# Cross-attention on one Trainium2 core: from rounds to turns of two rounds

## The chip, the core and the metric

The kernel runs on one core of a Trainium2 chip. A core has five engines with a queue of instructions each: PE multiplies matrices, DVE (vector), ACT (scalar) and POOL (GpSimd) work element by element, SP starts transfers. An engine takes its instructions strictly in the order in which the program lists them, and an instruction may wait on semaphores that another engine raises. PE reads SBUF and writes PSUM, which has eight banks of 512 fp32 columns; DVE and ACT reach both memories, POOL only SBUF.

The metric is the device time of one execution in microseconds (us), lower is better. PE is granted its full clock over the whole span (1.00 in every stretch below, the 2.4 GHz level).

## The reference, cut to what matters

Two layers of gated cross-attention and feed-forward on `x` (16, 128, 128) with a context of 96 channels. The change touches the second cross-attention: 16 heads of 64 channels, 128 queries and 128 keys per batch element, and one extra "null" key in front of them.

```python
x = layer_norm(x, g_norm)
q = x @ Wq;  k, v = split(context @ Wkv)           # 16 heads of 64
nk, nv = null_kv                                   # one more key and value, the same for all
k = concat([nk, k]);  v = concat([nv, v])
sim = (q * s) @ (k * s).T                          # (b, h, 128, 129)
attn = softmax(where(full_mask, sim, -max))        # the mask is all ones
out = layer_norm((attn @ v) @ Wout, g_out)
x = x + tanh(g_xattn[1]) * out
...
x = x + tanh(g_ffn[1]) * ffn_int8(layernorm(x))    # needs a maximum over all of x
```

The kernel takes `nk` off every key and `nv` off every value in the projections. A softmax does not change when a number is added to all scores of a row, so the null key's score becomes 0, and `nv` is added back after the product with the values.

## The kernel before

All of it is one block of hand-written instruction lists. A first stage (0 to about 108 us) does the first layer, the setup of the weights and the projections of keys and values. The attention follows, then a feed-forward network on 8-bit values, with two global maxima.

The attention is cut into **steps**: a step is one batch element and four heads (128 queries x 4 x 128 keys), 64 in all (`NS`). Two steps make a **round** (two batch elements, the same four heads; `NR` is 32), four rounds make a **pair** of batch elements (`RPP` is 4). A step goes through these stations:

- PE: scores, four matmuls of 64 x 128 by 64 x 129 (line 1191). The 129th key column is zero, so that its logit is the null key's 0; the keys lie in SBUF in rows of 129 columns (`K1`).
- DVE: row maxima, negated (line 1977), one reduction of 128 x 4 x 129 per step.
- ACT: four exponentials of 128 x 129 with the maximum as bias; each is followed by an instruction that reads out the sum of the row, here into spare columns of PSUM (line 990).
- DVE: denominator and its reciprocal (lines 1986 and 1990), two tiny operations. The null column is subtracted there once per masked key, counted in `masked`.
- POOL: division by it (line 574).
- PE: four transposes (line 1064) into bank 4, DVE copies them to SBUF (line 1971, `PTs`, two buffers).
- PE: product with the values (line 1497), both steps of a round into bank 5; ACT copies it with the null value as bias (line 970, `oT`, one buffer).
- PE: product with `Wout`, summed over the four rounds of a pair (line 1511, bank 7); ACT copies the sum to SBUF (line 976). DVE and POOL then normalise, add to `x` and begin the next norm.
- PE also projects the queries of a later pair once a round, six matmuls in split fp32r (lines 1068 to 1070, bank 6), which ACT copies (line 981).

Scores of a step take two banks at 258 columns each, so a round fills banks 0 to 3. Round m of the lists holds scores and maxima of round m, exponentials, denominators and divisions of m-1, transposes and values of m-2, and `Wout` of m-3. On PE a round reads: transposes of one step, queries, `Wout`, transposes of the other step, `Wout`, values, scores. On DVE: copy, denominator, copy, denominator, some work of the pair, both maxima.

Semaphores that matter: scores wait for the denominator of the step two before (`den_done`), the transposes for the division (`p_ready`) and, as bank 4 is the only one, for the copy of the step before (`pt_out`).

## Time and profile before

| | us |
|---|---|
| median of 3 runs (316.18, 318.48, 318.10) | 318.1 |
| the profiled execution, its own time | 316.18 |
| its span, first to last instruction | 314.3 |
| first scores to the statistics of the last output (113.37 to 271.70) | 158.33 |

In that span PE is busy for 92%, DVE for 77%, ACT for 74%, POOL for 51%. "Busy" is from start to recorded end of an instruction; matmuls overlap in the pipeline, so a busy PE says little of how fast it goes. The chain that ended last lies on PE for 72%. The timeline lists instructions in order of time, merged where alike; behind a row in brackets stands the idle time before it and who ended it. In a merged row the first number is the start of the first instruction and the second the time to the end of the last. Each fp32 matmul of full precision shows as two instructions, so 16 rows of scores are 8 matmuls; a transpose shows as one.

### The profile page before, as it was taken

What the parts mean: (1) busy time and instruction counts of PE and PEld (TensorE: products, weight loads), DVE (VectorE), ACT (ScalarE), POOL (GpSimd) and SP (SyncE); (2) the same over time, 40 slices, a digit from 0 to 9 for tenths busy, and PEclk for the clock granted to TensorE, in tenths of its full rate; (3) what the DMA queues carried; (4) which work ended last, traced back from release to release, by engine and by line L of the source; (5) the groups of instructions that cost most, each with busy time, mean ns of one, the idle gap of its engine ahead of it and who ended that gap; (6) DMA issues with size and microseconds to landing.
All of it is one profiled execution on the core that took longest, in us unless ns stands there. A gap on an engine that the chain in (4) does not pass through costs nothing.

```text
span 314.3 us, 7704 instructions
## 1 busy us (share of the span) xinstructions
PE 288.2 (92%) x2594; PEld 235.7 (75%) x2594; DVE 242.5 (77%) x726; ACT 231.4 (74%) x780; POOL 161.3 (51%) x230
## 2 busy tenths in 40 slices
PE   7688999999999869999999999999999998977765
PEld 6567768686776658889899898898998877742455
DVE  3798999999977427677787787877877878658875
ACT  2777596969899677787787877878878767429290
POOL 2124617243543115556969789686766855553200
PEclk9999999999999999999999999999999999999999
DMA  5841010002020000000000000000000000000004
GB/s 155 198 118 27 1 27 1 0 3 67 3 67 1 2 0 0 2 3 3 2 1 2 2 1 3 2 2 4 1 2 2 1 2 1 2 2 0 1 2 133
DMA packets 11478, 6.67 MB, mean 21 GB/s; under 512 B 3824, under 2 KB 10992, under 8 KB 11440
## 3 DMA queue, kind: packets, MB, share of 16 engines
q1 hardware_dynamic: 10560, 5.99, 6.9%
q8 instruction: 21, 0.34, 0.5%
q10 hardware_dynamic: 880, 0.20, 0.3%
q14 instruction: 17, 0.14, 0.1%
HBM read 5.14 MB, written 1.05 MB: 20 GB/s over the span
## 4 chain that ended last, share of the span: by engine, by line
PE 72%; DVE 11%; ACT 8%; issue 3%; DMA 2%; SPq 2%; POOL 1%; ACTq 0%; DVEq 0%
PE psum L1064 16%; PE psum L1191 10%; PE psum L1497 10%; PE psum L1511 9%; PE psum L1068 7%; PE psum L1070 6%; PE psum L1069 6%; DMA KT<-in_L_ffn_w_down 2%; ACT work L1055 2%; DVE hgm L2150 2%; DVE nmx L1977 2%; SPq L387 2%; PE psum L1598 1%; DVE work L1971 1%; PE psum L1288 1%
## 5 line engine op out<-in xcount | busy, mean ns | idle before, releaser
L990 ACT ACTIVATE work<-psum,nmx 128x129 f32<-128x129 f32 x256 | 83.4, 420 | 22.8 <-DVE nmx L1977 22.8
L574 POOL TENSOR_TENSOR work<-work,rden 128x512 f32<-128x512 f32 x63 | 65.7, 1042 | 46.8 <-DVE rden L1990 46.2
L1064 PE MATMUL psum<-ident,work 128*128 128x128 f32 (+2 forms) x376 | 58.8, 282 | 3.7 <-DVE work L1971 2.6
L1977 DVE TENSOR_REDUCE nmx<-psum 128x4 f32<-128x516 f32 x64 | 41.6, 689 | 25.6 <-PE psum L1191 25.4
L990 ACT ACTIVATION_READ_ACCUMULATOR work<-psum,nmx 128x1 f32 x256 | 58.9, 230 | 0.0
L1068 PE MATMUL psum<-split 97*128 97x512 f32 (+1 forms) x128 | 52.0, 406 | 1.5 <-issue 0.8
L1064 PEld LDWEIGHTS psum<-ident,work 128*128 128x128 f32 (+2 forms) x376 | 41.1, 142 | 13.5 <-issue 3.6
L1971 DVE COPY work<-psum 128x512 f32<-128x512 f32 x63 | 43.2, 686 | 4.1 <-PE psum L1064 0.3
L1070 PE MATMUL psum<-split 97*128 97x512 f32 (+1 forms) x128 | 43.3, 338 | 0.0
L1069 PE MATMUL psum<-split 97*128 97x512 f32 (+1 forms) x128 | 43.2, 338 | 0.0
L1191 PE MATMUL psum<-KT,work 64*128 64x129 f32 x512 | 37.5, 285 | 2.5 <-DVE den L1986 1.8
L1511 PE MATMUL psum<-work 128*128 128x128 f32 x256 | 38.7, 275 | 0.1
L1191 PEld LDWEIGHTS psum<-KT,work 64*128 64x128 f32 x512 | 31.2, 187 | 8.2 <-issue 3.8
L1497 PE MATMUL psum<-work,V 128*64 128x128 f32 x512 | 35.2, 279 | 0.2 <-DVE work L1971 0.2
L1511 PEld LDWEIGHTS psum<-work 128*128 128x128 f32 x256 | 33.6, 191 | 0.4 <-ACT work L1017 0.4
L1068 PEld LDWEIGHTS psum<-split 97*128 97x128 f32 (+1 forms) x128 | 24.3, 190 | 8.9 <-ACT KT L729 2.8
L1497 PEld LDWEIGHTS psum<-work,V 128*64 128x64 f32 x512 | 27.3, 136 | 4.3 <-DVE work L1971 0.4
L970 ACT ACTIVATE work<-psum,nv_col 128x512 f32<-128x512 f32 x31 | 21.3, 687 | 8.9 <-PE psum L1497 8.8
L1070 PEld LDWEIGHTS psum<-split 97*128 97x128 f32 (+1 forms) x128 | 24.1, 188 | 2.9
L740 ACT ACTIVATE V<-psum 128x512 f32<-128x512 f32 x32 | 19.0, 599 | 9.3 <-PE psum L1070 8.3
L1069 PEld LDWEIGHTS psum<-split 97*128 97x128 f32 (+1 forms) x128 | 24.4, 191 | 0.7
L981 ACT ACTIVATE work<-psum 128x512 f32<-128x512 f32 x28 | 21.0, 750 | 0.0
(196 smaller groups left out, 532.2 us busy)
## 6 DMA issues: line engine op xcount, KB each, us to landing
KT<-in_L_xattn_Wkv SPq DMA_DIRECT2D x2, 384.0 KB, 4.5
X<-in_x SPq DMA_DIRECT2D x1, 768.0 KB, 5.6
out_x<-X SPq DMA_DIRECT2D x3, 256.0 KB, 2.6
work<-in_ctx SPq DMA_DIRECT2D x3, 192.0 KB, 2.4
work<-in_L_xattn_Wq SPq DMA_DIRECT2D x1, 512.0 KB, 3.6
work<-in_L_xattn_Wout SPq DMA_DIRECT2D x1, 512.0 KB, 4.1
X<-in_x SPq DMA_DIRECT2D x1, 256.0 KB, 3.3
KT<-in_L_ffn_w_gate SPq DMA_DIRECT2D x1, 256.0 KB, 5.7
```

Source lines behind the costliest of these rows:

```text
L574: pool.tensor_tensor(sx_[:, :, 0:S], sx_[:, :, 0:S], bcast(rden[n % 2][:, :], S), ALU.mult).then_inc(p_ready.sem, 1)
L970: act.activation(oT, bank[5], ACT.Identity, bias=nv_col[:, 0:1]).then_inc(ot_out.sem, 1)
L990: ins = act.activation(Sx[n % 4][:, j, :], psum[:, here, (j // 2) * K1:(j // 2 + 1) * K1], ACT.Exp, bias=nmx[n % 2][:, j:j + 1], accum_out ...
L1064: return pe.transpose(dst, src, ident[0:m, 0:m])
L1068: pe.matmul(dst, a_hi, b_hi, start=True, stop=False)
L1069: pe.matmul(dst, a_hi, b_lo, start=False, stop=False)
L1070: return pe.matmul(dst, a_lo, b_hi, start=False, stop=True)
L1191: ins = pe.matmul(bank[2 * (n % 2) + j % 2][:, (j // 2) * K1:(j // 2 + 1) * K1], qT[rows, 2 * hg + j // 2, (b % 2) * S:(b % 2 + 1) * S], K ...
L1497: ins = pe.matmul(bank[5 if n < NS - 1 else 0][rows, at:at + S], V[:, b, HPU * hg + j, :], PTs[n % 2][:, j * S:(j + 1) * S], start=True, s ...
L1511: ins = pe.matmul(bank[7][:, h * D:(h + 1) * D], oT[:, at:at + S], wo[:, 2 * hg + j, :], start=(hg == 0 and h == 0 and j == 0), stop=(hg = ...
L1971: dve.tensor_copy(PTs[n % 2], bank[4]).then_inc(pt_out.sem, 1)
L1977: dve.tensor_reduce(nmx[n % 2][:, :].rearrange("p (c a) -> p c a", a=2), sim, AX_X, ALU.max, negate=True).then_inc(max_done.sem, 1)
```

## The change

- Scores lose the 129th column. A step now takes 2 x 128 columns of two banks, so a round fills exactly two banks, and four banks hold two rounds.
- The null logit is handled apart. DVE takes the maxima of a whole round in one reduction of 128 x 8 x 128 (line 2023 of the new kernel), and a second small operation takes the minimum of the negated maximum and 0 (line 2025). ACT computes the exponential of that, one instruction of 128 x 8 per round (line 1000); the denominator adds it `masked` times, where `masked` is now one minus the number of masked keys. The row sums go to SBUF (`key_sum`).
- The lists are written in **turns** of two rounds (`NT` is 16). Within a turn PE does transposes of a round, queries, `Wout` of a round, transposes, queries, `Wout`, then the values of both rounds, then the scores of both rounds.
- Transposes and values share banks 4 and 5: the transposes of a round fill both (one step each), DVE copies them out, the other round's transposes follow, and then the values of the two rounds land there. Bank 6 stays with the queries, bank 7 with `Wout`.
- There are now five buffers for the exponentials, four for the transposed ones, two for `oT`. They fit because the split value weights lie in their own buffers, freed before the attention (`late` takes their place).
- Transposes of an even round wait for the copies of values that last used the bank (`ot_out`); those of an odd round, for the copy of the step two before. Values wait for the copies that empty their bank. Scores wait for the exponentials of the round two before (`exp_done`), no more for denominators.
- The pair's later work (statistics, norms, residual) keeps its operations and moves by one to four rounds; the last two pairs' outputs are finished by DVE after the loop, not by POOL for the last but one.
- POOL's fill of the null key column is gone.

The core of the diff, in the order of the file: constants, then POOL (`normalise`), ACT (`exponents` and its loop), PE (`scores`, `p_transposes` and the loop), DVE (`maxima` and the loop):

```diff
-        T_LAG, WO_LAG = 2, 3
-        Y_AT = 6
+        NT = NR // 2
+        Y_AT, Y_STATS_AT, Y_AGGR_AT, RSTD_Y_AT, X3_AT = 9, 10, 11, 11, 12
+        X_STATS_AT, X_AGGR_AT, RSTD_X_AT, XN4_AT, GM_AT = 13, 14, 14, 15, 17
+        SPLIT_AT = 4
...
+            for M in range(NT + 1):
+                for k in range(2):
+                    for n in range(4 * (M - 1) + 2 * k, 4 * (M - 1) + 2 * k + 2):
+                        if 0 <= n < NS - 1:
+                            normalise(n)
+                    pair_work(2 * M + k)
...
             def exponents(n):
-                act.wait_ge(max_done.sem, max_done.at(n + 1))
-                if n >= 4:
-                    act.wait_ge(pt_done.sem, pt_done.at(n - 3))
+                r, h = divmod(n, 2)
+                act.wait_ge(max_done.sem, max_done.at(r + 1))
+                if h == 0:
+                    act.activation(null_exp[r % 2][:, :], nmx[r % 2][:, :], ACT.Exp)
+                if n >= 5:
+                    act.wait_ge(pt_done.sem, pt_done.at(n - 4))
...
+            for M in range(NT + 1):
+                for k in range(2):
+                    n = 4 * (M - 1)
+                    if n >= 0:
+                        exponents(n + k)
+                    if q_round(2 * M + k):
+                        q_round_evac(*q_round(2 * M + k))
+                if M >= 1:
+                    exponents(n + 2)
+                    exponents(n + 3)
+                for r in (2 * M - 4, 2 * M - 3):
+                    if in_rounds(r):
+                        o_evac(r)
...
             def scores(n):
-                if n >= 2:
-                    pe.wait_ge(den_done.sem, den_done.at(n - 1))
+                r, h = divmod(n, 2)
+                if r >= 2:
+                    pe.wait_ge(exp_done.sem, exp_done.at(2 * r - 2))
...
             def p_transposes(n):
+                elif r % 2 == 1:
+                    pe.wait_ge(pt_out.sem, pt_out.at(n - 1))
+                elif r >= 2:
+                    pe.wait_ge(ot_out.sem, ot_out.at(r - 1 + h))
...
+            for M in range(NT + 1):
+                both(round_transposes, 2 * M - 4)
+                queries(2 * M)
+                both(out_proj, 2 * M - 6)
+                both(round_transposes, 2 * M - 3)
+                queries(2 * M + 1)
+                both(out_proj, 2 * M - 5)
+                if M == NT:
+                    p_transposes(NS - 4)
+                both(round_values, 2 * M - 4)
+                both(round_values, 2 * M - 3)
+                both(round_scores, 2 * M)
+                both(round_scores, 2 * M + 1)
+            p_transposes(NS - 3)
             p_transposes(NS - 2)
+            both(out_proj, NR - 4)
             p_transposes(NS - 1)
+            both(out_proj, NR - 3)
+            both(round_values, NR - 2)
+            both(round_values, NR - 1)
+            both(out_proj, NR - 2)
+            both(out_proj, NR - 1)
...
+            def maxima(r):
+                dve.wait_ge(sim_done.sem, sim_done.at(2 * r + 2))
+                sim = psum[:, 2 * (r % 2):2 * (r % 2) + 2, :].rearrange("p a (k t) -> p (a k) t", t=S)
+                dve.tensor_reduce(rmx[r % 2][:, :], sim, AX_X, ALU.max, negate=True).then_inc(round_max.sem, 1)
+                dve.wait_ge(round_max.sem, round_max.at(r + 1))
+                dve.tensor_scalar(nmx[r % 2][:, :], rmx[r % 2][:, :], 0.0, None, ALU.min).then_inc(max_done.sem, 1)
...
+            for M in range(NT + 1):
+                old, new = 4 * (M - 2), 4 * (M - 1)
+                if old >= 0:
+                    p_evac(old)
+                    p_evac(old + 1)
+                if new >= 0:
+                    denominators(new)
+                if old >= 0:
+                    p_evac(old + 2)
+                if new >= 0:
+                    denominators(new + 1)
+                if old >= 0:
+                    p_evac(old + 3)
+                if M == NT:
+                    p_evac(NS - 4)
+                pair_work(2 * M)
+                if new >= 0:
+                    denominators(new + 2)
+                pair_work(2 * M + 1)
+                if new >= 0:
+                    denominators(new + 3)
+                if M < NT:
+                    maxima(2 * M)
+                    maxima(2 * M + 1)
+            last_normalise()
+            p_evac(NS - 3)
+            p_evac(NS - 2)
+            x_aggregate(NPAIR - 3)
+            y_statistics(NPAIR - 2)
...
```

How this moves instructions is seen at two places. First DVE in the middle of the attention: before, one round and the start of the next (line 1977 is the maxima, 1971 the copy of transposes, 1986 and 1990 denominator and reciprocal, 2043 statistics of `x`):

```order
L1977 TENSOR_REDUCE nmx<-psum 128x4 [waits sim_done] x2
L1971 COPY work<-psum 128x512 [waits ot_done,pt_done]
L1986 SCALAR_TENSOR_TENSOR den<-work,masked,psum 128x4 [waits p_ready,exp_done]
L1990 RECIPROCAL rden<-den 128x4 [waits den_done]
L1971 COPY work<-psum 128x512 [waits ot_done,pt_done]
L1986 SCALAR_TENSOR_TENSOR den<-work,masked,psum 128x4 [waits p_ready,exp_done]
L1990 RECIPROCAL rden<-den 128x4 [waits den_done]
L2043 BN_STATS stx<-X 128x6 [waits x3_done]
L2043 BN_STATS stx<-X 128x6
L1977 TENSOR_REDUCE nmx<-psum 128x4 [waits sim_done] x2
L1971 COPY work<-psum 128x512 [waits ot_done,pt_done]
```

Now, a turn from its maxima to the next ones (line 2023 is the reduction, 2025 the minimum with 0, 2016 the copy, 2038 and 2042 denominator and reciprocal):

```order
L2023 TENSOR_REDUCE rmx<-psum 128x8 [waits sim_done]
L2025 TENSOR_SCALAR nmx<-rmx 128x8 [waits round_max]
L2023 TENSOR_REDUCE rmx<-psum 128x8 [waits sim_done]
L2025 TENSOR_SCALAR nmx<-rmx 128x8 [waits round_max]
L2016 COPY work<-psum 128x512 [waits ot_done,pt_done] x2
L2038 SCALAR_TENSOR_TENSOR den<-null_exp,masked,key_sum 128x2x2 [waits p_ready,exp_done]
L2042 RECIPROCAL rden<-den 128x4 [waits den_done]
L2016 COPY late<-psum 128x512 [waits ot_done,pt_done]
L2038 SCALAR_TENSOR_TENSOR den<-null_exp,masked,key_sum 128x2x2 [waits p_ready,exp_done]
L2042 RECIPROCAL rden<-den 128x4 [waits den_done]
L2016 COPY late<-psum 128x512 [waits ot_done,pt_done]
...
L2038 SCALAR_TENSOR_TENSOR den<-null_exp,masked,key_sum 128x2x2 [waits p_ready,exp_done]
L2042 RECIPROCAL rden<-den 128x4 [waits den_done]
```

Before, each copy of transposes came after two reductions of one round; now the copies of a turn stand behind the reductions of two rounds, each with its minimum, and two of the four denominators come after the last copy.

Second PE. Before, one round from its transposes to the next scores (line 1064 transposes, 1068 to 1070 queries, 1511 `Wout`, 1497 values, 1191 scores):

```order
L1064 MATMUL psum<-ident,work 128x128 x4
L1068 MATMUL psum<-split 128x256
L1069 MATMUL psum<-split 128x256
L1070 MATMUL psum<-split 128x256
...
L1511 MATMUL psum<-work 128x128 x2
L1064 MATMUL psum<-ident,work 128x128 x4
L1511 MATMUL psum<-work 128x128 x2
L1497 MATMUL psum<-work,V 64x128 x8
L1191 MATMUL psum<-KT,work 128x129 x8
```

Now, the second half of a turn: the second round's transposes (line 1074), queries (1078 to 1080), `Wout` (1539), the values of both rounds (1523) and the scores of both (1202):

```order
L1074 MATMUL psum<-ident,work 128x128 x8
L1078 MATMUL psum<-split 128x256
L1079 MATMUL psum<-split 128x256
L1080 MATMUL psum<-split 128x256
...
L1539 MATMUL psum<-work,late 128x128 x4
L1523 MATMUL psum<-work,V 64x128 x8
L1523 MATMUL psum<-late,V 64x128 x8
L1202 MATMUL psum<-KT,work 128x128 x16
```

The other half, ahead of this, is the same transposes, queries and `Wout` once more. So two rounds now hold the groups transposes, queries, `Wout`, transposes, queries, `Wout`, values, scores, where they held each of these seven groups twice.

## Rows read from the trace of the kernel before

**Rows 1.** The page: busy times, and the chain that ended last by engine.

```profile
PE 288.2 (92%) x2594; PEld 235.7 (75%) x2594; DVE 242.5 (77%) x726; ACT 231.4 (74%) x780; POOL 161.3 (51%) x230
...
PE 72%; DVE 11%; ACT 8%; issue 3%; DMA 2%; SPq 2%; POOL 1%; ACTq 0%; DVEq 0%
```

**Rows 2.** Windows: length, busy (instructions) of PE, PEld, DVE, ACT, POOL; PEclk, DMA.

```profile
122.11:242.95 120.84, 120.84 (x1352) 109.03 (x1350) 93.74 (x257) 98.34 (x456) 86.76 (x119) 1.00 0.01 2
242.95:262.29 19.34, 17.51 (x200) 15.32 (x198) 15.38 (x44) 14.23 (x70) 13.09 (x17) 1.00 0.01 1
262.29:271.70 9.41, 8.66 (x92) 7.42 (x91) 6.09 (x17) 6.34 (x22) 6.74 (x10) 1.00 0.01 3
113.37:122.11 8.74, 6.60 (x68) 5.26 (x69) 5.36 (x14) 6.36 (x34) 4.42 (x6) 1.00 0.00 0
```

**Rows 3.** Timeline of PE, a round with queries: start, us, line, operation.

```profile
160.78 1.16 PE L1191 MATMUL psum<-KT,work 64*128 64x129 f32 x16
161.87 0.66 PE L1064 MATMUL psum<-ident,work 128*128 128x128 f32 x4
162.28 0.36 PE L1068 MATMUL psum<-split 128*128 128x256 f32 x1
...
163.08 0.60 PE L1511 MATMUL psum<-work 128*128 128x128 f32 x4
163.58 0.63 PE L1064 MATMUL psum<-ident,work 128*128 128x128 f32 x4
164.05 0.61 PE L1511 MATMUL psum<-work 128*128 128x128 f32 x4
164.59 1.09 PE L1497 MATMUL psum<-work,V 128*64 128x128 f32 x16
165.61 1.16 PE L1191 MATMUL psum<-KT,work 64*128 64x129 f32 x16
```

**Rows 4.** Timeline of DVE, the same round and the end of the one before.

```profile
160.39 0.18 DVE L1990 RECIPROCAL rden<-den 128x4 f32<-128x4 f32 x1
160.49 0.46 DVE L1998 BATCH_NORM_STATS2 sty<-work 128x6 f32<-128x128 f32 x2
161.54 1.30 DVE L1977 TENSOR_REDUCE nmx<-psum 128x4 f32<-128x516 f32 x2 [0.60 <-PE psum L1191]
162.76 0.68 DVE L1971 COPY work<-psum 128x512 f32<-128x512 f32 x1
```

**Rows 5.** Timeline of PE, one of the last rounds, without queries.

```profile
252.62 1.16 PE L1191 MATMUL psum<-KT,work 64*128 64x129 f32 x16
...
254.21 0.61 PE L1511 MATMUL psum<-work 128*128 128x128 f32 x4
255.43 0.63 PE L1064 MATMUL psum<-ident,work 128*128 128x128 f32 x4 [0.61 <-DVE work L1971]
255.90 0.61 PE L1511 MATMUL psum<-work 128*128 128x128 f32 x4
```

**Rows 6.** Timeline of ACT, the same round as rows 3.

```profile
162.27 0.37 ACT L990 ACTIVATE work<-psum,nmx 128x129 f32<-128x129 f32 x1 [0.69 <-DVE nmx L1977]
162.54 0.17 ACT L990 ACTIVATION_READ_ACCUMULATOR work<-psum,nmx 128x1 f32 x1
...
164.70 0.76 ACT L981 ACTIVATE work<-psum 128x512 f32<-128x512 f32 x1
```

**Rows 7.** Timeline of DVE near 278 us: small operations in a chain.

```profile
277.80 0.29 DVE L2117 TENSOR_REDUCE gx<-psum 128x1 f32<-128x128 f32 x1 [0.58 <-PE psum L1555]
278.13 0.21 DVE L2119 TENSOR_SCALAR sx<-gx,tg 128x1 f32<-128x1 f32 x1
```

**Rows 8.** Timeline of ACT after the attention: its smallest activation.

```profile
272.20 0.20 ACT L1030 ACTIVATE ms<-tg 128x1 f32<-128x1 f32 x1
```

**Rows 9.** Groups by line on POOL: busy us, mean ns.

```profile
L574 POOL TENSOR_TENSOR work<-work,rden 128x512 f32<-128x512 f32 x63 | 65.7, 1042 | 46.8 <-DVE rden L1990 46.2
...
L606 POOL TENSOR_TENSOR X<-X,work 128x256 f32<-128x256 f32 x7 | 5.2, 736 | 0.5
```

307 lines of the change are left out of this document (138 added, 169 removed).

## The prediction

> **What bounds the kernel now.** The page puts PE first: busy for 92% of the span, 72% of the chain [rows 1]. The windows then say where the time lies: from the scores of round 2 to those of round 27 PE is busy without a gap, 25 rounds in 120.84 us, 4.834 each [rows 2]. That invites the reading "PE is the limit, so fewer changes between kinds of matmul are time saved". The next window speaks against it: of its four rounds three have no query projections, 0.8 us less work for PE, and yet they take 19.34 / 4 = 4.835 us each, with PE idle for 1.83 us in all [rows 2]. In each of the three PE stands before the second transposes for 0.61 us until DVE's copy is there [rows 5].
>
> So I followed the time from scores to the second transposes. Without queries it is 255.43 - 252.62 = 2.81 us [rows 5], with them 163.58 - 160.78 = 2.80 [rows 3]: the same. It is made of scores to the first maxima 0.76 (160.78 to 161.54), two reductions 1.22 (to 162.76), the copy and the start of the transposes 0.82 (to 163.58) [rows 3, 4]. Then PE alone: transposes 0.47, `Wout` 0.54, values 1.02, next scores [rows 3]. 2.80 + 0.47 + 0.54 + 1.02 = 4.83. **The bound is a loop PE - DVE - PE**, and the queries only fill its wait: with them PE reaches the second transposes some 0.06 us before the copy releases them, which no busy share shows.
>
> **The turn, step by step.** I write the same loop for a turn of two rounds, zero at its first score.
>
> - Scores of a whole round before the reduction can start: 0.76 plus four more matmuls. In a group a matmul of two rows starts every 0.11 us (16 rows of values: 1.09 less the last one's 0.27, over 7 gaps, is 0.12, the first gap being long [rows 3]). 1.20.
> - Reduction over 1024 columns. 128 columns take 0.29 [rows 7]; of 516 columns two take 1.30 and stand 0.61 apart, so one takes 0.69 [rows 4]. That is 1.04 ns per column, so 0.69 + 508 x 1.04 ns = 1.22. Not shown before: bounds 1.07 (columns alone) and 1.38 (twice 0.69).
> - The minimum with 0 waits for the reduction: a dependent small operation starts 0.04 after the end of its source (277.80 + 0.29 to 278.13 [rows 7]), and the next instruction follows a small one after 0.10 (160.39 to 160.49 [rows 4]). 0.14; bounds 0.10 and 0.25.
> - Both again for the second round, since the copies are queued behind it: 2 x 1.36 = 2.72.
> - First copy to second round's transposes: 0.82 as before. The other step's transposes need the second copy, 0.61 later, then 0.47. With queries until `Wout` 0.72 more. 2.62.
> - `Wout` of a round, four matmuls: 0.54 + 4 x 0.11 = 0.98. Values of two rounds: 1.02 + 8 x 0.11 = 1.90.
>
> Sum: 1.20 + 2.72 + 2.62 + 0.98 + 1.90 = **9.42 us** per turn, against 2 x 4.834 = 9.67: a gain of 0.25.
>
> PE alone, without that wait: scores 1.09 + 0.88, twice transposes and queries (0.41 + 0.44 + 0.80), `Wout` 0.90 and 0.99, values 1.90 [rows 3]: 9.06. The change does save PE 0.6 us per turn, but 0.36 of it is spent waiting for DVE: at 4.5 us PE is ready for the second transposes, the copy allows them at 1.20 + 2.72 + 0.82 = 4.74, and the second copy costs another 0.14.
>
> The other engines in that turn. ACT can start exponentials at 1.20 + 1.22 + 0.04 + 0.17 + 0.04 = 2.67. One exponential with its sum takes (164.70 - 162.27) / 8 = 0.304 [rows 6], a step 1.21, the null exponentials at most 0.20 each [rows 8]. The second query copy must wait for PE: 4.74 + 1.80 + 0.2 = 6.74, then 0.76 at most [rows 6], null 0.20, two steps 2.43: 10.13. The last denominator (0.35) ends at 10.5, and the next turn's first reduction is due at 9.42 + 1.20 = 10.62. **The cover is thin: 0.1 to 0.2 us.** POOL has four divisions of 1.04, and in its heaviest turn four more operations of 0.4 to 0.74 [rows 9]: 2.8 + 4.2, under 8.5 even with a down-weight step. Its residual is done at about 9.2, before DVE's statistics want it. Copies of values (0.69 each, from 10.1) free banks 4 and 5 at 10.9 and 11.5; the next transposes want them at 9.42 + 1.97 = 11.4 and 11.8. The 129th column itself is 1 in 129 of the scores, under 0.01 us a round; POOL's memset lies in an idle stretch.
>
> **The ends.** Filling: the first scores stay at 113.37. Turn 1 has two rounds' exponentials in front of its reductions: 2.67 + 4 x 1.21 + 0.40 = 7.9, plus a denominator 0.4 gives 8.3; reductions, copy and transposes, queries until 8.3 + 2.72 + 0.82 + 1.80 = 13.7; query copy, null and two exponential steps until 17.3, denominator, and the reductions of turn 2 start at 17.7. That turn's zero is then 16.5. Before, round 4 has its scores at 8.74 + 2 x 4.83 = 18.4 [rows 2]. Gain 1.9.
>
> Thirteen turns follow: 13 x 0.25 = 3.2.
>
> Draining, from the scores of round 30. Before: 4.83 + 9.41 = 14.2 to the statistics of the last output [rows 2]. Now the exponentials of 30 and 31 run side by side with nothing for PE behind them. POOL divides at 5.6, 6.6, then gain and residual of a pair (1.5), and the third division ends at 10.2; PE from 10.4: transposes 0.47, `Wout` 0.89, transposes 0.55, `Wout` 0.89, four steps of values 2.0, so 15.2; last copy 0.3 + 0.69 + 0.14 and `Wout` 1.1: 17.4. Loss 3.2. DVE has its queue (two pairs' norms) done at about 17.2, just in time; after that nothing changes.
>
> Sum: -1.9 - 3.2 + 3.2 = -1.9; with the unrounded terms -2.0. The profiled execution has 316.2 (span 314.3 and 1.8 around it), so 314.2; it is the lowest of three, and against the median 318.1 the forecast is **316.1**. Bounds of the reduction and its minimum (1.17 to 1.63) would move a turn by -0.38 (then PE binds) to +0.54, the ends by +-1.5.
>
> **Rivals.**
>
> 1. *PE is the bound after all.* If a pass over two full banks is cheaper (1.04 or less), the wait at the second transposes goes and a turn takes 9.06: 13 x 0.36 = 4.7 more, 311.4. For it: PE's fullness, and that the reduction's price is extrapolated. Against: the rounds without queries. The Trainium skill, TensorEngine Tiling (Array Packing), Key Properties, says that changing the tiling mode drains PE; values and scores are tiled differently, and of six changes in two rounds three go; by that rule alone the time comes down with PE's, to the 311.4. The trace agrees in part: values and scores, the two tiled kinds, take 1.02 and 1.09 where eight gaps of 0.11 are 0.88 [rows 3], so a change costs 0.14 to 0.2; that is in the 9.06.
> 2. *The ends eat it.* Each step of the 17.4 and the 16.5 is serial, and one late wait (a statistic of DVE behind POOL's residual, ahead of the last denominator) costs about 1 us. With 2 us more, 318.1, no change.
> 3. *Slower: ACT becomes the loop.* The sums of the exponentials now go to SBUF. Today reading one takes 0.17, yet the next exponential follows 0.05 after its start [rows 6]. If that read were no longer hidden, 0.42 instead of 0.30 each, the loop second transposes, queries, query copy, null, eight exponentials, denominator, reductions, copy is 1.80 + 0.2 + 0.76 + 0.2 + 3.4 + 0.4 + 2.72 + 0.82 = 10.3: 13 x 0.9 = 11.5 more, some 328. It passes 9.42 from 0.31 each, equals today's 9.67 at 0.34, and is slower by 1% from about 0.36. At 0.38 it gives 9.98 and 323. ScalarE: Activation LUTs, Step-by-step, in the Trainium skill says PSUM is the faster destination for ScalarE; it has no number, and no row here has a sum in SBUF.
> 4. *The change doesn't do what it says:* the order shows the new groups; no chance of its own.
>
> **Chances.** Forecast loop 0.50; PE bound 0.17; ends 0.20; ACT loop 0.13. A measurement of this kernel can tell about 1% (3.2 us) from no change. Faster by over 1% needs under 314.9: all of rival 1 and 0.3 of the forecast, 0.32. Slower by over 1%: most of rival 3, 0.12. Within: 0.56. The forecast's own range is 313.5 to 318.5; with rivals, 311 to 320 leaves out the ACT loop and a little of rival 1.
>
> **What would show it.** In the new profile: first scores of one turn to those of the next 9.42; PE idle about 0.2 at line 1074 of the second round, released by DVE line 2016, or just a later start; reductions at 1.22 and 1.36 apart; exponentials 0.30 apart; turn 2's scores about 16 us after the first, last statistics 17.4 after the scores of round 30. Wrong if the reduction is far from 1.22, if PE's gap is named ACT (exponentials at the scores), or if turns alternate in length, which would be POOL's residual in every second one.

## The result, and the profile after

| | before | after | ratio, 95% interval |
|---|---|---|---|
| median of 20 runs each, us | 316.60 | 321.62 | 1.015 [1.0125, 1.0175] |
| profiled execution, us (span) | 316.2 (314.3) | 321.2 (319.4) | |

The change makes the kernel 1.5% slower; 316.1 was forecast, within 311 to 320. That forecast was 2.0 below a median of three executions before, 318.1; the median of twenty is 316.60, which makes it 314.6. Against the profiled execution it was 314.2. Either way 7.0 us have to be found. The page after answers to [rows 1]:

```profile
PE 288.1 (90%) x2594; PEld 238.7 (75%) x2594; DVE 256.3 (80%) x730; ACT 237.7 (74%) x811; POOL 157.8 (49%) x225
...
PE 37%; DVE 26%; ACT 18%; issue 7%; POOL 6%; DMA 3%; SPq 2%; ACTq 0%; DVEq 0%; POOLq 0%
```

PE's share of the chain falls from 72% to 37%, DVE's and ACT's grow. DVE is 14 us busier; 32 minima at 0.14 would be 4.5 of that. In the groups by line the minima are 8.1, the denominators grew by 8.6 and the normalisations of 128x128 by 5.0, while reductions and copies fell.

The windows after, cut at the first scores of all (turn 0), of turn 2, of turn 15 and at the statistics of the last output (columns as in [rows 2]):

```profile
113.66:131.55 17.89, 12.44 (x124) 11.15 (x124) 10.40 (x25) 11.69 (x65) 6.79 (x8) 0.81 0.00 1
131.55:258.74 127.19, 122.33 (x1406) 112.42 (x1405) 107.59 (x267) 107.58 (x505) 89.15 (x122) 1.00 0.01 2
258.74:276.71 17.97, 15.93 (x180) 14.49 (x179) 15.85 (x46) 12.68 (x49) 11.31 (x17) 1.00 0.01 2
...
160.70:170.09 9.39, 9.39 (x111) 8.65 (x109) 7.03 (x17) 8.12 (x41) 8.36 (x13) 1.00 0.01 3
170.09:180.32 10.23, 9.39 (x110) 8.64 (x109) 8.77 (x25) 8.39 (x42) 7.58 (x13) 1.00 0.01 2
```

Fill 17.89 (forecast 16.5), 13 turns of 127.19 / 13 = 9.78 (9.42), drain 17.97 (17.4), first scores 0.3 later: 1.4 + 4.7 + 0.6 + 0.3 = 7.0. The 0.3 says nothing about the change: in most profiled executions of the changed kernel's variants the first scores start between 112.0 and 113.9. The turns aren't alike. From 131.55 they last 10.16, 9.38, 9.61, 9.39, 10.23, 9.53, 10.24, 9.53, 10.22, 9.57, 10.02, 9.56, 9.75. The 9.38 of the shortest is close to the forecast's loop of 9.42; in the long one at 170.09 PE is busy for the same 9.39 and stands for the rest. That alternation was the prediction's own sign for something wrong at POOL.

DVE in the long turn that begins at 170.09 (start, us, line):

```profile
170.43 0.49 DVE L2094 BATCH_NORM_STATS2 stx<-X 128x6 f32<-128x128 f32 x2 [0.47 <-POOL X L615]
170.92 0.66 DVE L2038 SCALAR_TENSOR_TENSOR den<-null_exp,masked,key_sum 128x4 f32<-128x4 f32 x1
171.61 0.18 DVE L2042 RECIPROCAL rden<-den 128x4 f32<-128x4 f32 x1
171.71 1.19 DVE L2023 TENSOR_REDUCE rmx<-psum 128x8 f32<-128x1024 f32 x1
172.93 0.65 DVE L2025 TENSOR_SCALAR nmx<-rmx 128x8 f32<-128x8 f32 x1
173.50 1.21 DVE L2023 TENSOR_REDUCE rmx<-psum 128x8 f32<-128x1024 f32 x1
174.74 0.17 DVE L2025 TENSOR_SCALAR nmx<-rmx 128x8 f32<-128x8 f32 x1
174.82 1.29 DVE L2016 COPY work<-psum 128x512 f32<-128x512 f32 x2
176.03 0.21 DVE L2038 SCALAR_TENSOR_TENSOR den<-null_exp,masked,key_sum 128x4 f32<-128x4 f32 x1
```

POOL in the same stretch:

```profile
170.82 0.74 POOL L495 TENSOR_TENSOR split<-xT,split 128x256 fp32r<-128x256 f32 x1
171.51 2.04 POOL L584 TENSOR_TENSOR work<-work,rden 128x512 f32<-128x512 f32 x2
173.51 1.20 POOL L628 TENSOR_TENSOR work<-work,wdT 128x128 f32<-128x128 f32 x3
```

Read the two together. A denominator over four elements takes 0.21 at 176.03 and 0.66 at 170.92, where it ends at 171.58, 0.02 after POOL's operation of 170.82 (171.56). The minimum takes 0.17 at 174.74 and 0.65 at 172.93, where it ends at 173.58, 0.03 after POOL's pair of divisions (173.55). So **the small VectorE operation is held: it lasts until the POOL operation that was already running has ended**. In this trace it is so for each of the 26 denominators that started while a division, a split or the residual of POOL still had over 0.3 us to go: all end 0.02 after it. The reciprocal keeps its 0.18 and the reductions, which read PSUM, their 1.19 and 1.21 under the same divisions.

Not every POOL operation holds. Beside the normalisation's TENSOR_SCALAR (L603) the denominator is free:

```profile
165.79 0.24 DVE L2038 SCALAR_TENSOR_TENSOR den<-null_exp,masked,key_sum 128x4 f32<-128x4 f32 x1
164.97 1.59 POOL L603 TENSOR_SCALAR work<-work,mvy,rstdy 128x128 f32<-128x128 f32 x2
```

Three denominators of this trace took 0.23 to 0.24 there with over 0.7 to go, three minima 0.27 with 0.6 to go, and three minima 0.17 beside the small power of L590. No experiment takes this difference apart.

The two holds explain the length of the turn at 170.09: the reduction is due 1.20 after the scores, at 171.29, and starts 0.42 late; the held minimum adds 0.65 - 0.17 = 0.48. That is 0.90; the turn is 10.23 - 9.38 = 0.85 too long, so 0.05 less. PE shows the delay where the forecast looked for 0.2:

```profile
175.66 1.23 PE L1074 MATMUL psum<-ident,work 128*128 128x128 f32 x8 [0.84 <-DVE work L2016]
```

The groups of DVE after; before, the denominator, which then read the sums from PSUM, took 219 ns in the mean:

```profile
L2023 DVE TENSOR_REDUCE rmx<-psum 128x8 f32<-128x1024 f32 x32 | 38.6, 1208 | 5.0 <-PE psum L1202 5.0
L2038 DVE SCALAR_TENSOR_TENSOR den<-null_exp,masked,key_sum 128x4 f32<-128x4 f32 x64 | 22.6, 353 | 20.6 <-ACT work L1005 15.9
```

The Trainium skill has this as a rule (SBUF — State Buffer, Who interferes with whom): VectorE and GpSimd have a pair of SBUF ports in common, which a VectorE instruction with two inputs in SBUF, or in a mode that uses both ports, takes exclusively against a GpSimd instruction that reads SBUF, and the loser waits for the other's whole instruction; on trn2 a reduction never contends. The trace agrees in the 0.66, 0.65 and 1.21 above, and not in the 0.24 beside L603, which reads SBUF too; there the measurement decides.

The exponentials of ACT after, answering to [rows 6]:

```profile
139.02 0.60 ACT L993 ACTIVATE work<-psum 128x512 f32<-128x512 f32 x1 [0.53 <-PE psum L1080]
139.51 0.20 ACT L1000 ACTIVATE null_exp<-nmx 128x8 f32<-128x8 f32 x1
139.61 0.36 ACT L1005 ACTIVATE work<-psum,nmx 128x128 f32<-128x128 f32 x1
139.86 0.20 ACT L1005 ACTIVATION_READ_ACCUMULATOR work<-psum,nmx 128x1 f32 x1
139.96 0.36 ACT L1005 ACTIVATE work<-psum,nmx 128x128 f32<-128x128 f32 x1
```

They start 0.343 apart in the mean of this chain (139.61, 139.96, 140.30, 140.64) instead of 0.304: the accumulator is read 0.25 after the start, as in the mean before, and the next exponential follows 0.09 instead of 0.05 later. The query copy takes 0.49 of the engine, not the 0.76 of the forecast.

In the fill PE waits for turn 1's scores, and the granted clock falls to half, which is the 1.2 GHz level, behind the wait:

```profile
119.46 1.65 PE L1202 MATMUL psum<-KT,work 64*128 64x128 f32 x16 [3.75 <-ACT work L1005]
122.35 2.08 PE L1202 MATMUL psum<-KT,work 64*128 64x128 f32 x16 [1.24 <-ACT work L1005]
124.36 1.97 PE L1074 MATMUL psum<-ident,work 128*128 128x128 f32 x8
...
127.14 1.04 PE L1074 MATMUL psum<-ident,work 128*128 128x128 f32 x8
```

```profile
120.00:122.00 2.00, 1.11 (x12) 0.82 (x8) 0.40 (x2) 2.00 (x14) 1.60 (x2) 0.50 0.00 0
122.00:124.00 2.00, 1.65 (x15) 1.68 (x16) 1.68 (x4) 0.20 (x2) 1.44 (x2) 0.50 0.00 0
124.00:126.00 2.00, 2.00 (x14) 1.78 (x11) 1.50 (x3) 1.60 (x9) 0.00 (x0) 0.50 0.00 0
126.00:128.00 2.00, 2.00 (x16) 1.94 (x14) 1.61 (x5) 0.66 (x2) 0.49 (x1) 0.80 0.00 0
```

Eight transposes take 1.97 at the lower level and 1.04 at the upper. Before, the clock was 1.00 in this stage [rows 2].

### The profile page after: what moved, and what is told of

Its sections match the earlier page's. It is cut to its first block, busy times and chain, and to the rows that moved or that the text cites. A ratio compares the mean times of both kernels' runs of the same rounds, so it can differ in the third digit from the quotient of the medians.

```text
span 319.4 us, 7701 instructions
## 1 busy us (share of the span) xinstructions
PE 288.1 (90%) x2594; PEld 238.7 (75%) x2594; DVE 256.3 (80%) x730; ACT 237.7 (74%) x811; POOL 157.8 (49%) x225
## 4 chain that ended last, share of the span: by engine, by line
PE 37%; DVE 26%; ACT 18%; issue 7%; POOL 6%; DMA 3%; SPq 2%; ACTq 0%; DVEq 0%; POOLq 0%
PE psum L1074 10%; DVE rmx L2023 9%; ACT work L1005 8%; PE psum L1078 6%; PE psum L1080 5%; PE psum L1079 5%; DVE den L2038 3%; POOL work L584 3%; DVE work L2016 2%; ACT late L1005 2%; DMA KT<-in_L_ffn_w_down 2%; DVE hgm L2221 2%; ACT work L1065 2%; PE psum L1539 2%; PE psum L1202 2%
## 5 line engine op out<-in xcount | busy, mean ns | idle before, releaser
L1005 ACT ACTIVATE work<-psum,nmx 128x128 f32<-128x128 f32 x208 | 73.3, 383 | 0.0
L2023 DVE TENSOR_REDUCE rmx<-psum 128x8 f32<-128x1024 f32 x32 | 38.6, 1208 | 5.0 <-PE psum L1202 5.0
L1202 PE MATMUL psum<-KT,work 64*128 64x128 f32 x512 | 35.5, 288 | 5.9 <-ACT work L1005 5.0
L2038 DVE SCALAR_TENSOR_TENSOR den<-null_exp,masked,key_sum 128x4 f32<-128x4 f32 x64 | 22.6, 353 | 20.6 <-ACT work L1005 15.9
L1078 PE MATMUL psum<-split 128*128 128x256 f32 (+1 forms) x96 | 37.3, 389 | 1.3 <-issue 0.8
L1080 PE MATMUL psum<-split 128*128 128x256 f32 (+1 forms) x96 | 31.0, 323 | 0.0
L1079 PE MATMUL psum<-split 128*128 128x256 f32 (+1 forms) x96 | 31.0, 323 | 0.0
L1078 PEld LDWEIGHTS psum<-split 128*128 128x128 f32 (+1 forms) x96 | 18.6, 194 | 5.5 <-issue 2.0
L741 ACT ACTIVATE KT<-psum 128x512 f32<-128x512 f32 x32 | 18.6, 595 | 3.8 <-PE psum L1080 3.3
L2016 DVE COPY late<-psum 128x512 f32<-128x512 f32 x31 | 20.9, 675 | 0.4 <-PE psum L1074 0.4
L2016 DVE COPY work<-psum 128x512 f32<-128x512 f32 x32 | 20.6, 684 | 0.6 <-PE psum L1523 0.6
L1080 PEld LDWEIGHTS psum<-split 128*128 128x128 f32 (+1 forms) x96 | 18.4, 191 | 1.5
L1079 PEld LDWEIGHTS psum<-split 128*128 128x128 f32 (+1 forms) x96 | 18.6, 194 | 0.5
L1523 PE MATMUL psum<-work,V 128*64 128x128 f32 x256 | 17.5, 279 | 0.0
```

The lines of the kernel that those rows point to most:

```text
L741: act.activation(KTb[:, j, i * G:(i + 1) * G, 0:S], src.rearrange("p (b t) -> p b t", b=G), ACT.Copy).then_inc(kv_out.sem, 1)
L1005: ins = act.activation(Sx[n % 5][:, j, :], bank[2 * (r % 2) + j % 2][:, at * S:(at + 1) * S], ACT.Exp, bias=nmx[r % 2][:, col:col + 1], ac ...
L1078: pe.matmul(dst, a_hi, b_hi, start=True, stop=False)
L1079: pe.matmul(dst, a_hi, b_lo, start=False, stop=False)
L1080: return pe.matmul(dst, a_lo, b_hi, start=False, stop=True)
L1202: ins = pe.matmul(bank[2 * (r % 2) + j % 2][:, at * S:(at + 1) * S], qT[rows, 2 * hg + j // 2, (b % 2) * S:(b % 2 + 1) * S], KTb[rows, 2 * ...
```

## The experiments

Kernels named b_... are edits of the kernel before, a_... of the changed one. Ratios are to the kernel before, measured beside each on the same chip, with 95% intervals, so two kernels whose intervals overlap are told apart by their traces alone. "Turns" are the 13 from turn 2 on, "fill" is the first scores (those of turn 0 of the lists) to those of turn 2, both from the profiled execution.

| kernel | fill | mean turn | turns long / short | ratio |
|---|---|---|---|---|
| after | 17.89 | 9.78 | 10.2 / 9.4 to 9.6 | 1.015 [1.0125, 1.0175] |
| a_den_reduce | 17.93 | 9.56 | 9.85 / 9.4 | 1.0047 [1.0029, 1.0065] |
| a_min_reduce | 18.20 | 9.65 | 10.2 (one), 9.84 / 9.37 to 9.5 | 1.0068 [1.0048, 1.0088] |
| a_both_reduce | 17.62 | 9.43 | 9.7 (two) / 9.38 | 0.9991 [0.9966, 1.0017] |
| a_both_clock | 16.25 | 9.47 | 10.2, 9.7 (one each) / 9.38 | 0.9993 [0.9964, 1.0022] |
| a_no_min | 17.46 | 9.31 | 9.8 / 9.05 | 0.9923 [0.9895, 0.9951] |
| a_x_later | 18.19 | 9.87 | 10.2 / 9.4 to 9.75 | 1.0188 [1.0159, 1.0216] |
| a_keep_clock | 16.38 | 9.80 | 10.25 / 9.4 to 9.6 | 1.0116 [1.0091, 1.0141] |
| a_no_sums | 16.38 | 9.70 | 10.0 / 9.37 to 9.6 | 1.0031 [1.0009, 1.0052] |
| a_reduce_nomin | 17.94 | 9.09 | 9.46 (one) / 9.05 | 0.9822 [0.9794, 0.9849] |
| a_all | 16.19 | 9.10 | 9.79 (one) / 9.04 | 0.9800 [0.9774, 0.9825] |
| a_all_light_q | 15.72 | 8.73 | 9.1 / 8.49 | 0.9644 [0.9612, 0.9676] |
| a_nomin_clock | 16.25 | 9.30 | 9.8 / 9.05 | 0.9902 [0.9878, 0.9927] |
| a_full | 16.66 | 9.45 | 9.91 (one) / 9.41 | 0.9972 [0.9956, 0.9988] |
| a_ln_clock | 16.37 | 9.36 | 9.90 (one) / 9.32 | 1.0142 [1.0092, 1.0192] |
| a_ln_guard | 16.78 | 9.63 | 10.3, 9.9 (one each) / 9.54 | 1.0227 [1.0165, 1.0289] |

### What bounded the kernel before: b_light_q

```diff
-                        ins = q_proj(t, 2 * hg + c, bank[6][:, c * 2 * S:(c + 1) * 2 * S])
+                        w = slice((2 * hg + c) * P, (2 * hg + c + 1) * P)
+                        ins = pe.matmul(bank[6][:, c * 2 * S:(c + 1) * 2 * S], wq_hi[:, w], xs_hi[t % 2], start=True, stop=True)
```

> The kernel before, with two of the six matmuls of each query projection inside the attention (28 times); the two low-order products are left out, so queries are less exact. Theory of the prediction (the loop scores, maxima, copy, second transposes sets the 4.83 us of a round): no change, within 0.3% of the kernel before, PE idle before the second transposes about 0.5 us in every round. Rival (PE's own work is the bound): 28 x 0.47 = 13 us less.

Ratio 1.0051 [1.003, 1.0073]. The work was taken from PE in every round and the rounds stay at 4.83; PE now stands for what it lost:

```profile
163.54 0.61 PE L1511 MATMUL psum<-work 128*128 128x128 f32 x4
164.53 0.63 PE L1064 MATMUL psum<-ident,work 128*128 128x128 f32 x4 [0.38 <-DVE work L1972]
```

The loop PE - DVE - PE is shown. (The small loss is in the fill, 10.6 instead of 8.7 us to round 2, where the granted clock is 0.50 for 6.8 us from 116.2; before it was 1.00 there.)

### ScalarE's read-out and the denominator's operand: b_sums_sbuf, b_den_sbuf

```diff
-                                         accum_out=psum[:, 2 * (n % 2), 2 * K1 + j:2 * K1 + j + 1])
+                                         accum_out=key_sum[n % 2][:, j:j + 1])
```

> The kernel before, with one part of the change alone: the sums of the exponentials go to SBUF instead of spare PSUM columns, so the denominator reads two SBUF tensors. Theory 1 (the read-out of a sum into SBUF is dearer): an exponential with its sum 0.34 instead of 0.304 apart. Theory 2 (a DVE operation that reads two SBUF tensors waits for POOL's operation that is under way): the denominator's mean rises from 0.22 to about 0.35, up to 0.7 where a division is running. Both have slack in this kernel (ACT 0.69 and DVE 0.6 to 1.0 idle in each round), so the time should stay within 0.5%.

Ratio 1.005 [1.003, 1.0069]; the rounds keep their 4.83, and the loss is again in the fill (9.99 instead of 8.74, granted clock 0.83). In the kernel before, with nothing else changed, the exponentials go from 0.30 to 0.35 apart in the mean:

```profile
162.34 0.37 ACT L991 ACTIVATE work<-psum,nmx 128x129 f32<-128x129 f32 x1 [0.58 <-DVE nmx L1978]
162.60 0.20 ACT L991 ACTIVATION_READ_ACCUMULATOR work<-psum,nmx 128x1 f32 x1
162.70 0.36 ACT L991 ACTIVATE work<-psum,nmx 128x129 f32<-128x129 f32 x1
```

So the 0.04 belongs to the sum's place in SBUF. The denominator's mean rises as well, from 219 to 288 ns. The other half, the denominator reading a constant from SBUF and the sums left in PSUM:

```diff
-                                         in1=psum[:, 2 * (n % 2), 2 * K1:2 * K1 + HPU], op0=ALU.mult,
+                                         in1=other_sum[:, :], op0=ALU.mult,
```

> The kernel before, sums still to PSUM, but the denominator reads a constant SBUF tensor in their place, so the sums are left out of the result. This takes the two theories apart: exponentials stay 0.304 apart (theory 1), while denominators are stretched as in the run before (theory 2). If the stretch comes from the sums' late arrival and not from POOL, denominators stay at 0.22. Time within 0.5%.

Ratio 1.0017 [1.0, 1.0033]; exponentials unchanged, but the same instruction is 106 ns longer in the mean. Group of this kernel, and behind it of the kernel before, in one window of the loop:

```profile
L1988 DVE SCALAR_TENSOR_TENSOR den<-work,masked,other_sum 128x4 f32<-128x4 f32 x50 | 16.3, 325 | 4.6 <-ACT work L991 2.6
```

```profile
L1986 DVE SCALAR_TENSOR_TENSOR den<-work,masked,psum 128x4 f32<-128x4 f32 x50 | 10.9, 219 | 4.5 <-ACT work L990 2.6
```

For this instruction the second operand in SBUF is what makes it one that is held; before, with that operand in PSUM, none of the 64 took over 0.22. The minimum has one operand and is held all the same, so this is not a rule for every form. In the kernel before neither cost the loop anything, since its denominators weren't on it.

### The two held operations: a_den_reduce, a_min_reduce, both

The denominator as a reduction over pairs (exponential of the null logit, sum), with ScalarE writing both into one tensor. The weight `masked`, 1 for these inputs, is left out here and in every kernel below with this reduction except a_full, a_ln_clock and a_ln_guard:

```diff
-                dve.scalar_tensor_tensor(out=den[n % 2][:, :].rearrange("p (c a) -> p a c", a=2),
-                                         in0=of_step(null_exp[r % 2], h), scalar=masked[:, b:b + 1],
-                                         in1=of_step(key_sum[r % 2], h), op0=ALU.mult, op1=ALU.add)
+                both_terms = terms[r % 2][:, :, :].rearrange("p (a h c) x -> p a h c x", a=2, h=2)[:, :, h, :, :]
+                dve.tensor_reduce(den[n % 2][:, :].rearrange("p (c a) -> p a c", a=2), both_terms, AX_X, ALU.add)
```

> The changed kernel, with the denominator made by a DVE reduction over the two terms lying side by side in one SBUF tensor, instead of an operation on two SBUF tensors. The weight masked (1 for every element here, since the mask is all ones) is left out. Theory 2: the reduction is not held by POOL, 0.2 in every case, and the turns of 10.2 us lose 0.2 to 0.4 each: 2 to 4 us less than the changed kernel, ratio 1.003 to 1.009. If only ACT's slower exponentials matter: no change, ratio 1.015.

A denominator takes 0.16 wherever it stands. The long turns fall from 10.2 to 9.85, and the only hold left on the way to their copies is the minimum's:

```profile
170.94 1.22 DVE L2022 TENSOR_REDUCE rmx<-psum 128x8 f32<-128x1024 f32 x1
172.20 0.64 DVE L2024 TENSOR_SCALAR nmx<-rmx 128x8 f32<-128x8 f32 x1
```

The scores of that turn start at 169.73, so the reduction is on time (1.21), and 9.38 + 0.64 - 0.17 = 9.85 against 9.84 measured.

The minimum, likewise as a reduction, whole computation kept:

```diff
-                dve.tensor_scalar(nmx[r % 2][:, :], rmx[r % 2][:, :], 0.0, None, ALU.min)
+                dve.tensor_reduce(nmx[r % 2][:, :], rmx[r % 2][:, :, :], AX_X, ALU.min)   # rmx[..., 1] is 0
```

> The changed kernel, whole computation, with the minimum with 0 written as a reduction over two terms (the negated maximum and a zero) instead of a TENSOR_SCALAR of 128x8. The first form took 0.14 to 0.17 free and 0.64 to 0.65 under a POOL operation. Theory (the hold is of the form, not of the place): the reduction takes 0.15 to 0.18 wherever it stands, also under POOL's divisions; the short turns stay at 9.38 and the long ones (10.2) fall by 0.2 to 0.45; ratio to before 1.008 to 1.012 instead of 1.015. Rival (without the minimum 8.2 us came back because its step itself is the price): nothing changes, 1.015. Rival (the hold moves to the next small operation behind it): long turns unchanged and the copies or denominators longer by what the minimum gives back.

At the same place, under two divisions of POOL, it takes 0.17, and the denominator ahead is still held:

```profile
169.81 0.72 DVE L2040 SCALAR_TENSOR_TENSOR den<-null_exp,masked,key_sum 128x4 f32<-128x4 f32 x1
170.57 0.18 DVE L2044 RECIPROCAL rden<-den 128x4 f32<-128x4 f32 x1
170.67 1.19 DVE L2025 TENSOR_REDUCE rmx<-psum 128x8 f32<-128x1024 f32 x1
171.90 0.17 DVE L2027 TENSOR_REDUCE nmx<-rmx 128x8 f32<-128x16 f32 x1
```

Long turns 9.84. Form, not place, decides. With both edits:

> The changed kernel with the minimum with 0 kept as a reduction over two terms, and the denominator as a reduction over two terms (masked weight, 1 for these inputs, left out). Alone the first took the mean turn from 9.78 to 9.65, the second to 9.56. If these holds are separate and the whole of what the forecast lacked per turn, they add: 9.78 - 0.14 - 0.22 = 9.42, which is the forecast's turn, and the time is 316.1 less nothing plus the fill's 1.4: 317, ratio to before 1.002 (with the statistics of x no longer waiting anywhere, the two lengths of turn within 0.1 of each other). Rival (both stand behind the same POOL operation, so the second gives what the first gave): 9.52 or more, ratio 1.004. Rival (ScalarE's 0.343 per exponential holds the rest): 9.52 or more as well, with PE waiting for ACT instead of DVE.

The mean turn is 9.43: the holds add (0.14 + 0.22), and what is left is the forecast's 9.42. The drain falls with them, from 17.97 to 17.41. With 27 and 12 matmuls in the fill as well (edit below):

> As the kernel with both small operations as reductions (masked weight left out), and with the matmuls without use in the fill. If the account of the forecast's error is complete: fill 16.4, turns 9.42, drain 17.4 to 18.0, time 1.1 to 1.5 below the kernel without the matmuls and at the forecast's place against before (0.994 times before, 314 when before measures 315.7). Rival (something else is open): 1 us or more above.

Fill, turns and drain are now 16.25, 123.08 and 17.40, together 156.7 us, where the forecast had 16.5 + 122.5 + 17.4 = 156.4:

```profile
112.33:128.58 16.25, 15.77 (x163) 12.36 (x164) 9.71 (x24) 11.29 (x61) 6.86 (x8) 1.00 0.00 1
128.58:251.66 123.08, 122.07 (x1407) 112.54 (x1405) 97.16 (x267) 108.35 (x507) 89.16 (x122) 1.00 0.01 2
251.66:269.06 17.40, 15.87 (x180) 14.48 (x179) 14.45 (x44) 12.64 (x49) 11.13 (x17) 1.00 0.01 1
```

So the forecast's error inside the attention is accounted for, to 0.3 us. Its end-to-end gain, 0.994 of the kernel before, did not come: the ratio is 0.9993, and 0.9991 without the matmuls, so that part of the expectation failed. The two traces show where the fill's 1.4 us went: the first turn is 0.5 longer (10.17 for 9.69), and from the last statistics to the end it takes 43.09 instead of 42.64, with the granted clock at 0.50 for 3.4 us from 298.6, where it was 1.00 without the matmuls. Such a fall also stands in traces without them (a_no_min, a_no_sums), so it need not be their doing; what brings it was not tested.

### The minimum away: a_no_min

```diff
-                dve.tensor_reduce(rmx[r % 2][:, :], sim, AX_X, ALU.max, negate=True)
-                dve.tensor_scalar(nmx[r % 2][:, :], rmx[r % 2][:, :], 0.0, None, ALU.min)
+                dve.tensor_reduce(nmx[r % 2][:, :], sim, AX_X, ALU.max, negate=True)
```

> The changed kernel without the minimum with 0: the reduction writes the rounds' negated maxima straight into the exponentials' bias (with the scores of this input the null logit never exceeds the maximum, so the same values are computed; what is left out is a guard). The minimum costs 0.14 per round in its free form and up to 0.65 where a division or a split of POOL runs beside it. Theory (turns are the sum PE, reductions, copies, transposes): reductions start 1.22 apart, short turns fall from 9.38 to 9.24 (the first round's minimum lies beside the second round's scores of PE at most in part; 9.10 if both count in full), turn 170 (10.23) loses another 0.5 because no small operation stands in front of the first copy; 13 turns give 2 to 4 us, ratio to before 1.003 to 1.009. Rival (the alternation of 10.2 and 9.5 comes from the statistics of x waiting for the residual): the two lengths stay 0.7 apart and only the 0.14 to 0.28 per turn is gained. Rival (ScalarE's exponentials, 0.343 apart, bound the loop): no gain, 319 to 321.

The ratio falls by 0.023, more than expected: a turn without holds goes from 9.38 to 9.05, and the mean falls by 0.47. From the first reduction to the first copy it now takes 2.27, where it was 2.68 (161.91 to 164.59) with the two minima:

```profile
162.10 2.35 DVE L2023 TENSOR_REDUCE nmx<-psum 128x8 f32<-128x1024 f32 x2
164.37 1.28 DVE L2016 COPY work<-psum 128x512 f32<-128x512 f32 x2
```

A minimum that isn't held thus costs the loop 0.20, not 0.14, because two reductions in a row start 1.14 apart, less than the 1.22 that one lasts. Without the minima the loop would be 9.38 - 0.41 = 8.97, an estimate; 9.05 is PE's own work, as a_all shows below. The minimum stands twice on the loop, and that one edit turns the loss into a gain over the kernel before (0.9923).

### Statistics of x later: a_x_later

```diff
-        X_STATS_AT, X_AGGR_AT, RSTD_X_AT, XN4_AT, GM_AT = 13, 14, 14, 15, 17
+        X_STATS_AT, X_AGGR_AT, RSTD_X_AT, XN4_AT, GM_AT = 14, 14, 14, 15, 17
```

> The changed kernel with the statistics of the updated x (DVE) moved behind the next turn's copies instead of ahead of them. Theory (in every second turn VectorE waits 0.47 for POOL's residual at the statistics, and all that stands behind, reduction and copies, shifts): that wait goes, the long turns fall from 10.2 to 9.7 or less, 5 of 13 turns give 2 to 2.5 us: 319 to 319.5. Rival (the long turns come from DVE's denominator and minimum being held while POOL's divisions run): long turns fall by 0.2 at most, or the held operations are merely others; under 0.5 us gained. Rival: the normalisation of the next four pairs gets its statistics 9 us later and the drain and the queries wait: 1 to 2 us slower.

(The moved statistics of the third last pair are also called after the loop.) This theory fell: no faster, long turns unchanged at 10.2. The wait for POOL's residual is gone, and in its place the denominator waits for ScalarE and is held as before:

```profile
170.09 0.66 DVE L2038 SCALAR_TENSOR_TENSOR den<-null_exp,masked,key_sum 128x4 f32<-128x4 f32 x1 [0.96 <-ACT work L1005]
170.78 0.18 DVE L2042 RECIPROCAL rden<-den 128x4 f32<-128x4 f32 x1
170.88 1.19 DVE L2023 TENSOR_REDUCE rmx<-psum 128x8 f32<-128x1024 f32 x1
```

The turn starts at 169.26, so the reduction is 0.42 late, the same as with the wait.

### ScalarE's part: a_no_sums

```diff
-                                         bias=nmx[r % 2][:, col:col + 1], accum_out=key_sum[r % 2][:, col:col + 1])
+                                         bias=nmx[r % 2][:, col:col + 1])
```

> The changed kernel without the sums of the exponentials (no reading of the accumulator; the denominator takes a constant of 64 in its place, from SBUF, in the same form), so that ScalarE's exponentials follow each other at 0.27 or less instead of 0.343 and a turn's 16 take 1.1 us less. The two small VectorE operations stay in the form that is held. Theory (in a turn of 9.38 ScalarE's last exponential and TensorE's scores release the reduction within 0.02 us of each other, so the cover is nil and a hold of the denominator goes straight into the turn): the denominators' holds lie in ScalarE's slack, only the minimum's hold of 0.48 in every second turn and perhaps that of the normalisation stay: short turns 9.38, long ones 9.8 to 9.9, mean 9.55, time 317.5 to 318.5 and ratio 1.006 to 1.009. Rival (holds cost what they last, cover or not): mean stays at 9.75 or more, ratio 1.013 to 1.015. Rival (ScalarE was the whole loss): 9.42 throughout, ratio 1.000 to 1.004.

The exponentials start 0.25 apart without any reading, less than the 0.30 of the kernel before. Mean turn 9.70, between theory (9.55) and rival (9.75), nearer to the rival, while the ratio, 1.0031, is lower than both had it. In the turn of 167.93 the reduction starts at 169.34, 0.21 late instead of 0.42; the statistics of x now wait 0.61 for the residual, and denominator (0.74) and minimum (0.65) are held as before. The holds cost about what they last; all of the reading of sums costs 0.09 per turn, and the 0.04 that SBUF adds to each exponential is a part of that. It matters more in the fill, where ScalarE's steps stand in the chain: 16.38 instead of 17.89, at much the same granted clock (0.79 and 0.81).

### The fill's clock: a_keep_clock

```diff
+                if M == 1:
+                    keep_clock_long(bank[7], 27)
                 both(round_scores, 2 * M)
+                if M == 1:
+                    keep_clock_long(bank[7], 12)
                 both(round_scores, 2 * M + 1)
```

> The changed kernel with 27 and 12 matmuls without use on a free bank, put on TensorE ahead of the two score rounds of turn 1, where it waits 3.75 and 1.24 us for the first copies and then shows a granted clock of 0.5 from 120 to 127 us. Theory: the dummies lie in the idle time, the granted clock stays 1.0 through 128, the 8 transposes at 124.4 take 1.1 instead of 1.97, and the scores of turn 2 start 0.7 to 1.2 us sooner after those of turn 1 (17.9 to about 16.9); the end moves by the same, 320.5 instead of 321.6. Rival: the fill is bound by DVE and ACT and the slow stretch lies beside them: the clock row is full, the span does not move. Rival: the dummies themselves come out late and push the scores: turn 1's first scores later than 119.5, span 0.2 to 0.5 longer.

The granted clock stays at 1.00 and the fill is 1.5 us shorter. The ratio falls by 0.0034 (1.1 us), less than the intervals can tell; here too the end, behind the last statistics, is 0.4 longer than in the changed kernel, with the clock at 0.50 for 3.4 us from 304.3.

### Together, and what binds then: a_all, a_reduce_nomin, a_all_light_q

Denominator as a reduction, no minimum, statistics of x later, matmuls in the fill:

> The changed kernel with four edits together: denominator as a reduction over two terms (masked weight, 1 for these inputs, left out), no minimum with 0, statistics of x later, and the matmuls without use in the fill. If the causes are separate and add, 3.3 (denominator, measured alone) + 2 to 4 + 1 to 2 + 0.5 to 1 off 320: 310 to 314, faster than the kernel before by 0.5 to 2 %, with turns of 9.2 to 9.3 and the clock full from 113 on. Rival (all of them take away the same delay, POOL's hold, and the last one to remain, the normalisation's 1.14, takes over): 314.5 to 316, equal to the denominator's gain alone plus 1 to 2. If ScalarE bounds (exponentials of two rounds, 16 x 0.343 = 5.5 of a turn, behind each other), turns stay above 9.38 and the time at 316.

309.44 us, a little below the expected 310 to 314. Turns after the first are 9.04, each like the next, and PE is never idle in them (from 138.55 to 247.00 it is busy for all of 108.45 us; what it lacks in this row is in the drain):

```profile
140.00:257.00 117.00, 116.11 (x1380) 110.09 (x1377) 95.46 (x243) 106.67 (x499) 91.63 (x126) 1.00 0.01 2
```

> The changed kernel with the denominator as a reduction (masked weight, 1 for these inputs, left out) and without the minimum, but with the statistics of x in their place and without the matmuls in the fill. Against the four edits together (309.4, turns 9.04 flat): if the statistics of x matter once the rest is gone, every second turn stays 0.1 to 0.4 above 9.04 and the time is 311 to 313; if they do not, turns are 9.04 flat and only the fill (17.9 instead of 16.4) is longer: 310.5 to 311.

The same 9.05 without the other two edits: the statistics of x don't matter here either. With 8 matmuls less per turn:

> The four edits together with 2 of the 6 matmuls of each query projection (4 of the 6 left out: terms of the products, output is not the reference's). Theory (with the holds gone TensorE is the bound: 9.04 per turn with nothing waiting, against 9.06 as the sum of its own work): 8 matmuls of 256 columns per turn go, 0.11 each by their pitch at full clock, 0.85 in all: turns fall to the loop's length without the minimum, 8.9 to 9.1 less what is not bound, I take 8.9 (9.38 less twice 0.14 for the minima is 9.10, of which the hidden part is open), and TensorE shows idle time again ahead of the second transposes, released by DVE. If TensorE were the only bound, turns of 8.2. If something else makes 9.04 (ScalarE: 106.7 of 117 busy), turns stay at exactly 9.04.

Turns of 8.49 and 9.10, from the sixth on in alternation. Since the shorter ones are under 9.04, TensorE was the bound. Now the loop through DVE sets them: four of the eight matmuls, 0.47, stood on it, and 8.97 - 0.47 is 8.50. In the longer ones TensorE stands 0.60 at the second transposes, released by DVE. In the one at 170.78 DVE's normalisation waited 0.58 for POOL (L597) and was then held for 1.06 by a division, so the reduction starts 1.85 after the scores instead of 1.21. That fits the 0.61 of this turn; no edit tests it.

### Versions that keep more of the computation: a_nomin_clock, a_full, a_ln_clock, a_ln_guard

> The changed kernel without the minimum with 0 (a guard that does nothing for these inputs) and with the matmuls in the fill; the denominator with its masked weight as it is. The two measured alone gave 7 and 1 us: 312 to 313, ratio 0.986 to 0.990, turns 9.05 and 9.8 in turn. Rival (fill and minimum give the same microsecond, since the minimum lay in the fill's chain too): 313.4, 0.992, as without the matmuls.

312.76 us, 1% faster than the kernel before with only the guard left out. The ratio is 0.002 below a_no_min's, which is inside the intervals. In a_full ScalarE multiplies the null terms by the masked weight:

```diff
+                act.activation(terms[r % 2][:, :, 1].rearrange("p (a h c) -> p a h c", a=2, h=2)[:, :, h, :],
+                               null_exp[r % 2][:, :].rearrange("p (a h c) -> p a h c", a=2, h=2)[:, :, h, :],
+                               ACT.Copy, scale=masked[:, unit(n)[0]:unit(n)[0] + 1])
```

> The changed kernel with the denominator as a reduction, the masked weight kept (ScalarE multiplies the null terms, one more ACTIVATE of 128x4 per step, some 0.2 each, four per turn), no minimum, and the matmuls in the fill. If TensorE's 9.04 binds and ScalarE's work grows from 8.25 to about 9.0 of a turn, it just fits: turns 9.04 to 9.3, 309.5 to 312.5. Rival (ScalarE becomes the loop): turns 9.5 and more, 316.

Turns of 9.41, between the two cases, and now it is ScalarE that DVE waits for, 25 times from 140 to 240, and PE's scores wait for it too (12 times, 1.9 us in all):

```profile
DVE den L2045 <- ACT terms L1009: 17.5, 25, 1.5
```

In a_ln_clock the weight's logarithm is the bias of the null terms' exponential, one more per round, and not four more instructions per turn:

> The changed kernel with the denominator as a reduction and the masked weight kept, as the logarithm of the weight in the bias of the null terms' exponential (two ACTIVATEs of 128x4 per round instead of one of 128x8 and none of the two multiplications that made ScalarE's chain the bound at 9.41), no minimum, matmuls in the fill. ScalarE then does 0.12 to 0.2 more per round than in the version at 9.04, and 0.4 less than in that at 9.41. Theory (TensorE's 9.04 binds unless ScalarE's work of a turn passes it): turns 9.04 to 9.15, time 309.5 to 311.5, plus up to 1.3 for a table load ahead of the logarithm if it isn't hidden. Rival (ScalarE's chain is already as long as TensorE's): 9.2 to 9.3.

> The same with the minimum with 0 kept, as a reduction over two terms: the whole computation of the changed kernel, with neither of the two small operations in a form that is held. Theory (loop of TensorE and VectorE: 9.38 in its short turns with a minimum per round): turns 9.38 to 9.45, 313.5 to 315, just below the kernel before. Rival: ScalarE's additional ACTIVATE lies on the loop as well: 9.5, 315.5.

Turns of 9.32 and 9.54 and ratios of 1.0142 and 1.0227 [1.0165, 1.0289]: both expectations failed. ScalarE's chain is the loop in a_ln_clock as its trace reads: the 0.28 over a_all's turn lies in the scores, which wait for exponentials and take 2.31 to the next transposes (155.38 to 157.69) instead of 2.04. No edit tests it. The turns alone don't explain the ratio of a_ln_clock: its first scores start only at 119.8 instead of 112.5. One more load of ScalarE's table ahead of them is 1.28 of that, PE then waits 1.69 for ScalarE and has a granted clock of 0.50 for 3.4 us from 103.2, and the rest stays open.

## Why the prediction was wrong, point by point

- **The loop before** was right (b_light_q). Rival 1, that PE binds the changed kernel, falls, since its turns without a hold take 9.38. Its number for PE alone, 9.06, is what a_all shows, 9.04.
- **The loop after** was right: the turns without a hold take 9.38 against 9.42, the reduction 1.19 to 1.22 against 1.22, and in a free round the reductions stand 1.35 apart (161.91 to 163.26) against 1.36. That last agreement is partly luck: it is 1.14 and 0.20, not 1.22 and 0.14 (a_no_min).
- **"0.14; bounds 0.10 and 0.25" for the minimum, and 0.35 for the last denominator: here it failed.** Both were priced from rows in which POOL was idle or the operand lay in PSUM [rows 7, 4]. Moving the sums to SBUF gave the denominator two SBUF operands, the minimum is new and on the loop, and both are held while POOL divides, splits or adds, up to 0.75. In the long turns POOL also has a pair's residual and split to do, and the denominator ahead of the reduction stands beside them; that fits the alternation, and with the holds gone the alternation is gone. a_both_reduce removes the two holds and finds the forecast's turn. This is 4.6 of the 7.0 us. Up to 1.1 of it goes as well when ScalarE is faster (a_no_sums), because a denominator's hold reaches the reduction only where ScalarE leaves it no cover.
- **"The cover is thin: 0.1 to 0.2"** was wrong in its price of an exponential, 0.304 for 0.343. Sixteen are 0.6 us, more than the cover; but the query copy was 0.27 too dear. With both mended, rival 3's sum for ScalarE's loop, 1.80 + 0.2 + 0.49 + 0.2 + 8 x 0.343 + 0.4 + 2.72 + 0.82, is 9.37: equal to PE's loop of 9.38. (The forecast's own sum at 0.38 is 9.94, not 9.98.) Rival 3 was right in its direction, by much less than its 323 to 328; ScalarE is a bound beside the other, not above it, until the denominators are held too.
- **POOL's residual, "done at about 9.2, before DVE's statistics want it"**: they waited 0.47, but a_x_later shows that removing this wait gains nothing while the denominator behind it is held.
- **The fill, 16.5**: 17.89. The clock was taken as full and it fell behind a wait of 3.75 us on PE, which the forecast's own steps contain; with the clock kept the fill is 16.38. ScalarE's reading of sums is a part as well, since a_no_sums gets 16.38 too, at the low clock; whether the two add no run shows.
- **The drain, 17.4**: 17.97. This 0.6 is the holds again: with both operations as reductions the drain is 17.41, with the denominator's alone 17.47. Rival 2 (the ends eat the gain) describes 2.0 of the 7.0 us by its place, but not by its cause.

## What to carry to other kernels

When an operand of a small VectorE operation moves from PSUM to SBUF, or a small SBUF operation is added to a loop, price it with what POOL does at that moment: beside the divisions, splits and residuals of this kernel its cost was up to the rest of POOL's instruction. A reduction over a short axis does the same arithmetic and wasn't held in any of these runs. And a thin cover is to be costed with every price at its worse end, since then each delay ahead of it goes straight into the loop.

## What the hardware showed that was not expected

- VectorE operations of 4 to 8 elements per partition took 0.17 to 0.22 free and up to 0.75 beside POOL's TENSOR_TENSOR of 128x256 and 128x512 (1.03 in a_no_sums). A normalisation of 128x128 (TENSOR_SCALAR, SBUF to SBUF) took 0.94 in the mean of the 13 turns after and 0.37 in the loop before. TENSOR_REDUCE (0.15 to 0.17 from SBUF) and RECIPROCAL (0.18) never stretched.
- POOL's TENSOR_SCALAR of 128x128 held none of them for its length: in all changed kernels 26 denominators took 0.21 to 0.24 beside it with 0.39 to 0.83 still to go.
- Reading the accumulator to SBUF instead of PSUM costs the next exponential 0.04 us.
- With PE idle for 3.75 us and then 1.24, the granted clock stood at 0.50 from 120.0 to 126.8 us; with matmuls in those gaps it was 1.00.
